# A graph layer on one core: one step of GpSimd's order in the first quad, and two steps of the end, are moved

## The chip, the core and the metric

The kernel runs on one core of a Trainium2 chip. The core has TensorE (matrix products, written to PSUM), VectorE, ScalarE and GpSimd (elementwise work), and SyncE, which here issues nearly all DMAs. Each engine works its own instructions in order; they meet only in semaphores. The metric is the device time of one launch in microseconds (us), lower is better. The program is written by hand, engine by engine; nothing reorders it.

## The reference

`x` has 128 graphs of 64 nodes with 128 features, `adj` the 64x64 weights of each graph. For every ordered pair of nodes (i, j) of a graph an edge network is computed, its outputs are summed over j with the weights, and a node network turns node and sum into an update:

```
w   = adjacency * (1 - eye(n))
h   = concat(slots_i, slots_j) @ We1 + be1            # per pair (i, j)
h   = (h - mean) * rsqrt(var + eps) * ge + bge        # layer norm over 128 features
e   = gelu(h) @ We2 + be2
msg = einsum('bij,bijd->bid', w, e)
out = slots + mlp(concat(slots, msg), Wn1, bn1, gn, bgn, Wn2, bn2)   # the same kind of network
```

All of it is fp32. We2 is applied after the weighted sum, so the per-pair work is a first product, a layer norm and a gelu.

## The kernel before

**Tiling.** A quad is four graphs (two pairs of graphs, `pair` 0 and 1); there are 32 quads, numbered 0 to 31. The edge work of a quad is 16 units of 8 tiles of 128 pairs x 128 features. Units 0 to 7 belong to the first pair of graphs, 8 to 15 to the second.

**A unit.** TensorE makes the normalised-but-unscaled edge values in one of three PSUM buffers (`u_product`, L809: two products of 512 columns, left operand `lsta`, right operand `gmov`). VectorE multiplies by the reciprocal deviation `rwa` (`scale`, L684, `z<-up,rwa`), ScalarE applies gelu (`edge_gelu`, L530), and TensorE sums over j with the edge weights (`weighted_sum`, L829, 32 products for four units, into the bank `msg`). `up` has three buffers, so TensorE can be at most three units ahead of VectorE.

**What a quad needs beforehand.** For quad k+2, during quad k: TensorE computes feature products (L765, L766), ScalarE copies them (`abT`, L473, L474), GpSimd squares them (`squares`, L337), TensorE forms the variances of all pairs (`variances`, L783), VectorE adds eps (`variance`, L612, writes `ve`) and makes a first guess of the reciprocal root (L618, writes `y`). GpSimd improves it by three Newton rounds (`newton`, L361 to L368, 12 operations, the last writes `r`). TensorE transposes `abG` (L772), ScalarE copies the result (`copy_ab`, L488, writes `ab`), and GpSimd splits it into a high and a low part (`split`, L344 and L346, writes `ab_hl`). SyncE stores `ab_hl` to DRAM (`store_products`, L236) and loads it back in the layout of `gmov` (`load_g`, L247 and L250, once per pair of graphs). During quad k+1 GpSimd makes the deviations (`deviations`, L381 to L387, write `s_hl`), which SyncE stores (L255) and loads as rows of `lsta` (`load_s`, L274). `r` is transposed (`transpose_r`, L789), copied, stored and loaded as `rwa` (L279, L284).

**What a quad needs afterwards.** The message sums are copied (`ms`, L502), transposed (`transpose_messages`, L838), copied (`mT`, L508), multiplied by the node weights (`node_hidden`, L845, L846), and VectorE adds a bias (`node_sum`, L666, writes `hpre`), which GpSimd prepared (`node_bias`, L405, L408). ScalarE takes the squares' sums (L523), GpSimd forms `rstd` (L420, L422) and scales (`normalise`, L426, writes `n1`). One quad later TensorE transposes `n1` (`transpose_n1`, L852), ScalarE applies gelu (`node_gelu`, L514, writes `g2T`), TensorE makes the output product (`node_output`, L858, into the bank `p`), VectorE adds the residual (`finish`, L674, writes `outs`), and SyncE stores the output (L289).

**The order.** Each engine has a function `iteration(k)` that is called for k = 0 to 33 (34 calls; the last two only finish quads 30 and 31). It writes the order out by hand. GpSimd's is: squares of k+2, deviations and edge weights of k+1, node bias and residual of k-1, Newton of k+2, normalise of k-1, split of k+2. SyncE's is: `load_g(k, 1)`, `load_s(k, 1)`, the input of k+3, the deviations' store of k+1, the output of k-2, `load_g(k+1, 0)`, `load_s(k+1, 0)`, store and load of `r` for k+1, and last `store_products(k+2)`. `load_g(k, 1)` waits until VectorE has done unit 15 of quad k-1 (it overwrites that quad's `gmov`). VectorE's `variance(k+2)` stands behind unit 5, its first guess behind unit 6; in quad 0 behind units 10 and 11. `variance(k)` waits for the deviations of quad k-1, since those read `ve`.

At the end, iteration 32 of TensorE transposes `n1` of quad 30, makes the last four units' weighted sums of quad 31, then quad 30's output product, and then goes on with quad 31's messages. These transposes wait for `out_done` of quad 30, because both use the bank `p`.

Of the kernel before, what the change touches and what calls it, by code (L numbers as in the profile page):

```python
# [10 lines left out]
ALU = mybir.AluOpType  # L11
# [3 lines left out]
B, N, D = 128, 64, 128  # L15
PAIRS = B // 2
QUADS = PAIRS // 2
EPS = 1e-5
UNITS = 16
# [22 lines left out]
WN_A, WN_B, WE2T, BE2_BC, BN1_R, BN2_R, WN2, GN_C, BGN_C = 0, 128, 256, 384, 512, 640, 768, 896, 897  # L42
# [51 lines left out]
def build(nc, xw, w1_in, w2_in, const_in, select_in, out):  # L94
    ctx = ExitStack()
    with ctx:
# [235 lines left out]
        def _(pool):  # L332
# [84 lines left out]
            def normalise(k):  # L417

                pool.wait_ge(var_done, k.count())
                nc.gpsimd.tensor_tensor(vpe[:], var[:], eps[:], ALU.add).then_inc(pool_rstd, 1)  # L420
                pool.wait_ge(pool_rstd, k.count())
                nc.gpsimd.tensor_tensor(rstd[:], vpe[:], minus_half[:], ALU.pow).then_inc(rstd_done, 1)  # L422
                pool.wait_ge(rstd_done, k.count())
                if (k - 1).exists():
                    pool.wait_ge(n1T_full, (k - 1).count())
                nc.gpsimd.tensor_tensor(n1[:], hpre[:], rstd[:].unsqueeze(2).to_broadcast([128, 2, D]),  # L426
                                        ALU.mult).then_inc(n1_done, 1)
# [18 lines left out]
            def iteration(k):  # L446
                if (k + 2).exists():
                    squares(k + 2)
                if (k + 1).exists():
                    deviations(k + 1)  # L450
                    select_weights(k + 1)
                if (k - 1).exists():
                    if k.c == 1:
                        pool.wait_ge(fold_done, 1)
                    node_bias(k - 1)
                    residual(k - 1)
                if (k + 2).exists():
                    newton(k + 2)
                if (k - 1).exists():
                    normalise(k - 1)  # L460
                if (k + 2).exists():
                    split(k + 2)

            schedule(iteration)
# [133 lines left out]
        def _(dve):  # L598
# [62 lines left out]
            def node_sum(k):  # L661
                dve.wait_ge(h_full, k.count())
                dve.wait_ge(vb_done, k.count())
                if (k - 1).exists():
                    dve.wait_ge(n1_done, (k - 1).count())
                nc.vector.tensor_tensor(hpre[:].rearrange("q a f -> q (a f)"), p[:, 0:256],  # L666
                                        vb[:].rearrange("q a f -> q (a f)"), ALU.add).then_inc(h_read, 1)

            def finish(k):
                dve.wait_ge(y_full, k.count())  # L670
                dve.wait_ge(xb_done, k.count())
                if (k - 2).exists():
                    dve.wait_ge(out_stored[k.ring(2)], (k - 2).slot_count(2))
                nc.vector.tensor_tensor(outs[:, k.ring(2)].rearrange("q a f -> q (a f)"), p[:, 0:256],  # L674
                                        xb[:, k.ring(2)].rearrange("q a f -> q (a f)"), ALU.add).then_inc(out_done, 1)

            def scale(k, u):
# [61 lines left out]
            def iteration(k):  # L739
                for u in range(UNITS):  # L740
# [13 lines left out]
                        first_guess(k + 2)  # L754
                    if u == 10 and (k - 1).exists():
                        node_sum(k - 1)

            schedule(iteration)

        @block.tensor  # L760
        def _(pe):
# [90 lines left out]
                    last = nc.tensor.transpose(p[:, 128 * a:128 * a + 128], n1[:, a], ident)  # L852
                last.then_inc(n1T_full, 1)

            def node_output(k):
                pe.wait_ge(g2_done, k.count())
                for a in range(2):
                    last = nc.tensor.matmul(p[:, 128 * a:128 * a + 128], g2T[:, a], w2[:, WN2:WN2 + D],  # L858
                                            start=True, stop=True)
                last.then_inc(y_full, 1)  # L860

# [32 lines left out]
            def iteration(k):  # L894
# [22 lines left out]
                def products_within(r):  # L917
# [9 lines left out]
                    if r == 1:  # L927
                        if two:
                            pe.wait_ge(abG_done, (k + 2).count())
                        if k.c == 0:  # L930
                            fold_weights()
                        if old.exists():
                            node_output(old)
                        if two and k.c:
                            variances(k + 2, p[:, 256:384])
# [15 lines left out]
                for r in range(ROUNDS):  # L951
# [13 lines left out]
                    if r >= 1 and k.exists():  # L965
                        weighted_sum(k, r - 1)
                    elif r == 0 and prev.exists():
                        weighted_sum(prev, 3)

            schedule(iteration)  # L970
# [66 lines left out]
```

## Time and profile before

| | |
|---|---|
| time, 3 runs | 695.42 us median (694.18 to 695.55) |
| profiled execution | 695.3 us, its span 693.1 us |
| TensorE products | 670.1 us busy, 97% |
| TensorE weight loads | 537.4 us, 78% |
| VectorE | 646.3 us, 93% |
| ScalarE | 643.8 us, 93% |
| GpSimd | 463.4 us, 67% |
| DMA | 106.01 MB moved, mean 153 GB/s |

The span is the time from the first to the last instruction of the profiled execution; the launch time contains some 2 us around it. A busy share is an average over a start, 32 quads of about 20 us and an end. TensorE's products are pipelined and their ends are modelled, so its 97% is a share of time with a product under way. The granted clock is the share of TensorE's full clock (2.4 GHz) that the chip granted in a stretch; 0.50 is the lower level of 1.2 GHz.

### The profile page before, as it was taken

The page shows a single profiled execution, that of the slowest core. Times are in us where ns is not written, and L with a number is a line of the kernel's source. Part 1 is how long each engine was busy: PE and PEld are TensorE (multiplying, and loading weights), DVE is VectorE, ACT ScalarE, POOL GpSimd, SP SyncE. Part 2 cuts the span into 40 slices and gives each one's busy share as a digit, 9 for nine tenths or more (in the row PEclk, how much of TensorE's full clock was granted, in tenths as well). Part 3 has the DMA queues.
Part 4 walks back from the last instruction along what each step waited for, and adds up shares of the span by engine and source line. Part 5 has one row for each costly group of instructions (what it writes and reads, how often), then busy time and mean ns, then how long its engine had stood idle before and what let it go on. Part 6 is the DMA issues. An engine that isn't in the chain of part 4 may idle for free.

```text
span 693.1 us, 25705 instructions
## 1 busy us (share of the span) xinstructions
PE 670.1 (97%) x10822; PEld 537.4 (78%) x10822; DVE 646.3 (93%) x690; ACT 643.8 (93%) x967; POOL 463.4 (67%) x825
## 2 busy tenths in 40 slices
PE   7798999999999999999999999999999999999995
PEld 5576888888888788888878887878888888887763
DVE  6896999999999999999999999999999999999992
ACT  6886999999999999999999999999999999999993
POOL 2756677668777667867767786766687777668312
PEclk9898999999999999999999999999999999999997
DMA  5736767666766766676766577676567757655620
GB/s 182 190 95 149 169 146 185 154 150 142 181 171 148 178 149 145 155 183 150 170 161 152 147 164 182 144 181 155 149 145 174 180 140 185 156 149 125 158 65 17
DMA packets 176387, 106.01 MB, mean 153 GB/s; under 512 B 54928, under 2 KB 165520, under 8 KB 176272
## 3 DMA queue, kind: packets, MB, share of 16 engines
q1 hardware_dynamic: 174688, 104.04, 62.1%
q8 instruction: 86, 1.41, 0.9%
q10 hardware_dynamic: 1584, 0.33, 0.2%
q14 instruction: 29, 0.24, 0.1%
HBM read 72.89 MB, written 31.46 MB: 151 GB/s over the span
## 4 chain that ended last, share of the span: by engine, by line
PE 85%; DVE 6%; DMA 4%; issue 1%; POOL 1%; ACT 1%; SPq 1%; POOLq 0%; ACTq 0%; DVEq 0%
PE up L809 34%; PE msg L829 31%; DVE z L684 5%; PE p L783 3%; PE p L858 2%; PE p L845 2%; PE p L846 2%; PE p L772 2%; PE p L765 2%; PE p L766 2%; PE p L852 2%; PE p L838 2%; DMA store_r<-rT 1%; DMA gmov<-store_ab 1%; DMA rwa<-store_r 1%
## 5 line engine op out<-in xcount | busy, mean ns | idle before, releaser
L684 DVE TENSOR_TENSOR z<-up,rwa 128x1024 f32<-128x1024 f32 x512 | 595.7, 1217 | 27.5 <-PE up L809 23.5
L530 ACT ACTIVATE g<-z 128x1024 f32<-128x1024 f32 x512 | 528.8, 1064 | 24.1 <-DVE z L684 15.7
L809 PE MATMUL up<-gmov,lsta 114*128 114x512 f32 x1024 | 317.1, 428 | 9.4 <-issue 3.4
L829 PEld LDWEIGHTS msg<-g,wsel 128*32 128x32 f32 x8192 | 218.1, 110 | 46.9 <-issue 35.5
L829 PE MATMUL msg<-g,wsel 128*32 128x129 f32 x8192 | 253.1, 275 | 0.3 <-ACT g L530 0.3
L809 PEld LDWEIGHTS up<-gmov,lsta 114*128 114x128 f32 x1024 | 180.5, 197 | 59.5 <-issue 19.8
L337 POOL TENSOR_TENSOR sq<-abT 128x512 f32<-128x512 f32 x31 | 32.3, 1042 | 125.2 <-ACT abT L474 110.9
L362 POOL TENSOR_TENSOR nt<-nt,ve 128x128 f32<-128x128 f32 x93 | 43.0, 462 | 7.3
L361 POOL TENSOR_TENSOR nt<-y 128x128 f32<-128x128 f32 x93 | 37.2, 400 | 15.9 <-DVE y L618 11.1
L363 POOL TENSOR_TENSOR nt<-newton_c,nt 128x128 f32<-128x128 f32 x93 | 37.2, 400 | 7.3
L346 POOL TENSOR_TENSOR ab_hl<-ab,ab_hl 128x512 fp32r<-128x512 f32 x31 | 40.3, 1299 | 2.5
L396 POOL TENSOR_TENSOR wsel<-xin,const 128x512 f32<-128x512 f32 x32 | 35.6, 1112 | 2.8 <-PE msg L829 2.8
L366 POOL TENSOR_TENSOR y<-y,nt 128x128 f32<-128x128 f32 x62 | 28.7, 463 | 4.9
L405 POOL TENSOR_TENSOR vb<-v_r,ms 128x256 f32<-128x256 f32 x32 | 19.8, 617 | 15.3 <-ACT ms L502 15.3
L383 POOL TENSOR_TENSOR s_hl<-ve,r 128x128 fp32r<-128x128 f32 x62 | 27.6, 467 | 0.0
L387 POOL TENSOR_TENSOR s_hl<-std,s_hl 128x256 fp32r<-128x256 f32 x31 | 22.7, 733 | 4.7 <-POOL s_hl L383 0.4
L845 PE MATMUL p<-wc,mT 128*128 128x128 f32 x128 | 25.3, 279 | 0.6 <-ACT mT L508 0.6
L408 POOL TENSOR_TENSOR vb<-vb,w 128x256 f32<-128x256 f32 x32 | 23.8, 743 | 2.5
L846 PE MATMUL p<-w_h,xin 128*128 128x128 f32 x128 | 25.2, 280 | 0.0
L845 PEld LDWEIGHTS p<-wc,mT 128*128 128x128 f32 x128 | 22.3, 195 | 3.4 <-ACT mT L508 0.8
L478 ACT ACTIVATE abG<-p,ge_c 128x256 f32<-128x256 f32 x32 | 24.3, 760 | 0.5 <-ACT rT L495 0.5
L422 POOL TENSOR_TENSOR rstd<-vpe,minus_half 128x2 f32<-128x2 f32 x32 | 22.4, 701 | 2.5
(113 smaller groups left out, 660.3 us busy)
## 6 DMA issues: line engine op xcount, KB each, us to landing
gmov<-store_ab SPq DMA_DIRECT2D x63, 512.0 KB, 5.4
store_ab<-ab_hl SPq DMA_DIRECT2D x32, 512.0 KB, 3.6
gmov<-store_ab SPq DMA_DIRECT2D x63, 256.0 KB, 5.7
xin<-in_xw SPq DMA_DIRECT2D x32, 320.0 KB, 5.9
lsta<-store_s SPq DMA_DIRECT2D x128, 64.0 KB
store_s<-s_hl SPq DMA_DIRECT2D x31, 256.0 KB, 3.5
out_x<-outs SPq DMA_DIRECT2D x32, 128.0 KB, 2.6
rwa<-store_r SPq DMA_DIRECT2D x32, 64.0 KB, 1.9
```

Of the source, the lines that this page charges most:

```text
L337: nc.gpsimd.tensor_tensor(sq[:], abT[:], abT[:], ALU.mult).then_inc(sq_done, 1)
L346: nc.gpsimd.tensor_tensor(ab_hl[:, :, :, 1], ab[:], ab_hl[:, :, :, 0].bitcast(F32), ALU.subtract).then_inc(lo_done, 1)
L361: step(nc.gpsimd.tensor_tensor(nt[:, 0], y[:], y[:], ALU.mult))
L362: step(nc.gpsimd.tensor_tensor(nt[:, 1], nt[:, 0], ve[:], ALU.mult))
L363: step(nc.gpsimd.tensor_tensor(nt[:, 0], newton_c[:, n:n + 1].unsqueeze(2).to_broadcast([128, 2, N]), nt[:, 1], ALU.subtract))
L396: nc.gpsimd.tensor_tensor(wsel[k.ring(2)][:, :, 0:4].rearrange("q (a t) p -> q a t p", a=2), w.unsqueeze(3).to_broadcast([128, 2, 64, 4]), ...
L530: nc.scalar.activation(g[:, slot, :, 0:D], z[:, slot], ACT.Gelu).then_inc(g_done, 1)
L684: nc.vector.tensor_tensor(z[:, u % Z_RING], up[k.unit(u) % U_RING][:], rv.unsqueeze(2).to_broadcast([128, TILES, D]), ALU.mult).then_inc(z ...
L809: last = nc.tensor.matmul(up[n % U_RING][:, 4 * par:4 * par + 4, :].rearrange("q t f -> q (t f)"), selector[:, h], gmov[pair][0:K_ROWS, 2 ...
L829: last = nc.tensor.matmul(msg[32 * c:32 * c + 32, 0:D + 1], ws[:, at0:at0 + 32], g[:, u % Z_RING, tile, 0:D + 1], start=(u % 8 == 0 and tl ...
L845: nc.tensor.matmul(o, mT[:, a], wc[:], start=True, stop=False)
L846: last = nc.tensor.matmul(o, xin[:, k.ring(X_RING), a, XT:XT + 128], w_h[:], start=False, stop=True)
```

## The change

Three places.

1. GpSimd's iteration 0: `split(2)` is called ahead of `newton(2)` instead of behind it. All other iterations keep their order.
2. TensorE's iteration 32: the output product of quad 30 stands ahead of the last weighted sums instead of behind them, and is written to the third buffer of `up`, whose last reader is unit 13 of quad 31. VectorE's `finish(30)` reads it there.
3. The scaling of quad 31's `hpre` by `rstd` is done by VectorE (`last_scaling`) instead of GpSimd.

```diff
@@ normalise (GpSimd)
                 nc.gpsimd.tensor_tensor(rstd[:], vpe[:], minus_half[:], ALU.pow).then_inc(rstd_done, 1)
+                if not (k + 1).exists():
+                    return
                 pool.wait_ge(rstd_done, k.count())
@@ iteration (GpSimd)
                     residual(k - 1)
+                if k.c == 0:
+                    split(k + 2)
                 if (k + 2).exists():
                     newton(k + 2)
                 if (k - 1).exists():
                     normalise(k - 1)
-                if (k + 2).exists():
+                if k.c and (k + 2).exists():
                     split(k + 2)
@@ VectorE
+            def last_scaling(k):
+                dve.wait_ge(rstd_done, k.count())
+                dve.wait_ge(n1T_full, (k - 1).count())
+                nc.vector.tensor_tensor(n1[:], hpre[:], rstd[:].unsqueeze(2).to_broadcast([128, 2, D]),
+                                        ALU.mult).then_inc(n1_done, 1)
+
             def finish(k):
+                src = up_flat[2] if k.c == QUADS - 2 else p
...
-                nc.vector.tensor_tensor(outs[:, k.ring(2)].rearrange("q a f -> q (a f)"), p[:, 0:256],
+                nc.vector.tensor_tensor(outs[:, k.ring(2)].rearrange("q a f -> q (a f)"), src[:, 0:256],
...
                     if u == 10 and (k - 1).exists():
                         node_sum(k - 1)
+                        if k.c == QUADS:
+                            last_scaling(k - 1)
@@ TensorE
-            def node_output(k):
+            def node_output(k, dst=p):
                 pe.wait_ge(g2_done, k.count())
...
-                        if old.exists():
+                        if old.exists() and k.c != QUADS:
                             node_output(old)
...
                     elif r == 0 and prev.exists():
+                        if k.c == QUADS:
+                            pe.wait_ge(z_done, prev.unit_count(UNITS - 3))
+                            node_output(old, up_flat[2])
                         weighted_sum(prev, 3)
```

GpSimd in iteration 0, before. `nt`, `y` and `r` are Newton's, `ab_hl` is written by the split, `sq` by the squares of quad 3, which begin iteration 1:

```order
L361 TENSOR_TENSOR nt<-y 128x128 [waits newton_step]
L362 TENSOR_TENSOR nt<-nt,ve 128x128 [waits newton_step]
L363 TENSOR_TENSOR nt<-newton_c,nt 128x128 [waits newton_step]
L368 TENSOR_TENSOR r<-y,nt 128x2x32x2 [waits rT_full,newton_step]
L344 CAST ab_hl<-ab 128x4x128 [waits ab_stored,ab_done]
L346 TENSOR_TENSOR ab_hl<-ab,ab_hl 128x4x128 [waits hi_done]
L337 TENSOR_TENSOR sq<-abT 128x512 [waits v_full,abT_done]
L381 TENSOR_TENSOR std<-ve,r 128x128 [waits s_stored,r_done]
```

The same place on GpSimd now, from the edge weights (`wsel`) of quad 1 on:

```order
L387 TENSOR_TENSOR s_hl<-std,s_hl 128x2x128 [waits s_hi_done,std_done]
L396 TENSOR_TENSOR wsel<-xin,const 128x128x4 [waits x_in1]
L344 CAST ab_hl<-ab 128x4x128 [waits ab_stored,ab_done]
L346 TENSOR_TENSOR ab_hl<-ab,ab_hl 128x4x128 [waits hi_done]
L361 TENSOR_TENSOR nt<-y 128x128 [waits y_done]
L362 TENSOR_TENSOR nt<-nt,ve 128x128 [waits newton_step]
L363 TENSOR_TENSOR nt<-newton_c,nt 128x128 [waits newton_step]
L366 TENSOR_TENSOR y<-y,nt 128x128 [waits newton_step]
```

The two operations of the split have moved past the twelve of Newton, which are followed directly by the squares of quad 3.

TensorE at the end of the program, before (`n` is `n1`; the 32 products into `msg` are the last weighted sums of quad 31, `p<-w,g2T` is the output product of quad 30):

```order
L829 MATMUL msg<-g,wsel 32x129 x32
L852 MATMUL p<-const,n 128x128 x2
L829 MATMUL msg<-g,wsel 32x129 x32
L858 MATMUL p<-w,g2T 128x128 x2
L838 MATMUL p<-const,ms 128x128 x2
L845 MATMUL p<-wc,mT 128x128
```

And now (the file is 13 lines longer there, so L829 is L842, L852 is L865, L858 is L871, L838 is L851, and L845 is L858):

```order
L842 MATMUL msg<-g,wsel 32x129 x32
L865 MATMUL p<-const,n 128x128 x2
L871 MATMUL up<-w,g2T 128x128 x2
L842 MATMUL msg<-g,wsel 32x129 x32
L851 MATMUL p<-const,ms 128x128 x2
L858 MATMUL p<-wc,mT 128x128
```

The output product has moved from behind the last 32 sum products to in front of them, and writes `up` instead of `p`.

## Rows read from the trace of the kernel before

**Rows 1.** The page: busy us of each engine, share of the span, instructions.

```profile
PE 670.1 (97%) x10822; PEld 537.4 (78%) x10822; DVE 646.3 (93%) x690; ACT 643.8 (93%) x967; POOL 463.4 (67%) x825
```

**Rows 2.** Chain of waits, 40 to 60 us: start us, us, what.

```profile
49.39 0.63 SPq L247
...
50.06 6.64 DMA gmov<-store_ab
56.70 1.94 issue
```

**Rows 3.** Timeline of GpSimd, 40 to 52 us: start us, us, operation, [idle before].

```profile
40.99 0.40 POOL L361 TENSOR_TENSOR nt<-y 128x128 f32<-128x128 f32 x1 [7.55 <-DVE y L618]
...
46.95 0.61 POOL L344 CAST ab_hl<-ab 128x512 fp32r<-128x512 f32 x1
47.64 1.31 POOL L346 TENSOR_TENSOR ab_hl<-ab,ab_hl 128x512 fp32r<-128x512 f32 x1
48.91 1.05 POOL L337 TENSOR_TENSOR sq<-abT 128x512 f32<-128x512 f32 x1
...
51.37 0.74 POOL L387 TENSOR_TENSOR s_hl<-std,s_hl 128x256 fp32r<-128x256 f32 x1
```

**Rows 4.** Timeline of VectorE, quads 0 to 3.

```profile
40.99 9.24 DVE L684 TENSOR_TENSOR z<-up,rwa 128x1024 f32<-128x1024 f32 x8
...
52.71 0.28 DVE L612 TENSOR_SCALAR ve<-p 128x128 f32<-128x128 f32 x1
...
59.87 3.49 DVE L684 TENSOR_TENSOR z<-up,rwa 128x1024 f32<-128x1024 f32 x3 [4.06 <-PE up L809]
...
71.74 4.62 DVE L684 TENSOR_TENSOR z<-up,rwa 128x1024 f32<-128x1024 f32 x4 [0.19 <-PE up L809]
...
81.12 4.68 DVE L684 TENSOR_TENSOR z<-up,rwa 128x1024 f32<-128x1024 f32 x4
...
91.98 4.62 DVE L684 TENSOR_TENSOR z<-up,rwa 128x1024 f32<-128x1024 f32 x4 [0.19 <-PE up L809]
```

**Rows 5.** Timeline of ScalarE, SyncE's queue and TensorE, 41 to 62 us.

```profile
41.88 0.59 ACT L488 COPY ab<-p 128x512 f32<-128x512 f32 x1
42.09 0.34 SPq L284 DMA_DIRECT2D rwa<-store_r  x1
...
50.79 0.34 PE L783 MATMUL p<-abT 128*64 128x64 f32 x4
...
54.95 0.27 PE L789 MATMUL p<-const,r 128*128 128x128 f32 x1
...
58.64 2.90 PE L809 MATMUL up<-gmov,lsta 114*128 114x512 f32 x6 [3.42 <-issue]
```

**Rows 6.** One slice: width, busy by engine (x count), granted clock, DMA share, GB/s.

```profile
57.00:58.00 1.00, 0.00 (x0) 0.00 (x0) 0.00 (x0) 0.00 (x0) 0.84 (x3) 0.87 1.07 264
```

**Rows 7.** Timeline of the end, 676 to 688 us.

```profile
676.74 1.97 PE L829 MATMUL msg<-g,wsel 128*32 128x129 f32 x64
...
678.64 0.44 PE L852 MATMUL p<-const,n 128*128 128x128 f32 x2
...
679.29 0.54 ACT L514 ACTIVATE g2T<-p,w 128x256 f32<-128x256 f32 x1
...
681.41 0.71 PE L858 MATMUL p<-w,g2T 128*128 128x128 f32 x4
681.55 0.27 ACT L502 COPY ms<-msg 128x129 f32<-128x129 f32 x1 [0.77 <-PE msg L829]
...
682.16 0.42 DVE L674 TENSOR_TENSOR outs<-p,xb 128x256 f32<-128x256 f32 x1 [2.74 <-PE p L858]
...
682.64 0.44 PE L838 MATMUL p<-const,ms 128*128 128x128 f32 x2 [0.52 <-DVE outs L674]
...
687.08 0.61 POOL L426 TENSOR_TENSOR n<-hpre,rstd 128x256 f32<-128x256 f32 x1
```

**Rows 8.** Waits between 110 and 660 us: us in total, times, longest.

```profile
POOL sq L337 <- ACT abT L474: 102.8, 26, 4.7
```

## What I expect, and why

> **What bounds the kernel now.** I read the busy shares first. TensorE is busy for 97% of the span, VectorE and ScalarE for 93%, GpSimd for 67% [rows 1]: two engines move nearly in step, and GpSimd has room. An edit can then pay only where both TensorE and VectorE stand still, or at the two ends. So I read the waits along the time axis next. The one long hole is in quad 1, in front of its unit 8: VectorE's product there starts at 59.87 after 4.06 us idle, TensorE's at 58.64 after 3.42 us [rows 4, 5]. Third, the chain of waits through that hole: it runs back from TensorE over 1.94 us of "issue", a `gmov` load of 6.64 us, SyncE's issue of it at 49.39 [rows 2], and from there to GpSimd. On GpSimd the Newton steps of quad 2 run from 40.99 to 46.95 and only then the split (46.95 to 48.95) [rows 3]. SyncE's queue is in order, and the store of quad 2's split products stands in front of the loads for quad 1's second pair. So these loads wait for a split that waits behind Newton, although the copy that feeds the split had ended at 41.88 + 0.59 = 42.47 [rows 5]. Last, the end of the span [rows 7], where one small operation follows another across engines.
>
> **The head: GpSimd's split ahead of Newton.** The split is two operations, 0.61 and 1.31 us, together 2.00 with the gap [rows 3]. From 42.5 it ends at 44.5 instead of 48.95, and the store goes out at 44.55. Ahead of the store stands only the load of quad 1's `rwa`, issued at 42.09 [rows 5]. The load behind the store has a wait of its own: VectorE's unit 15 of quad 0. The row of eight products begins at 40.99 with unit 12 and takes 9.24 us, 1.155 each [rows 4], so unit 15 ends near 45.65. The load goes out at 45.7 instead of 49.39 [rows 2], 3.7 us earlier. The one for the selector weights `lsta` behind it moves as much. The trace gives no landing for `lsta`; TensorE's start at 58.64 bounds it from above. With 3.7 off, all has landed by 54.95.
>
> What is late next? TensorE would be ready at 54.95 + 0.27 = 55.22, the end of the r transpose in front of unit 8 [rows 5]. But Newton of quad 2 now begins at 44.6, not 40.99. It takes 5.96 us, so r is ready at 50.6 (the transpose wants it at 54.95: covered). Behind Newton stands the squares operation of quad 3, which started at 48.91 [rows 3]; it now starts at about 50.57, 1.66 later. From there everything on GpSimd in quad 1 is 1.66 us late. Two engines wait for that:
> TensorE's variance products of quad 3 started at 50.79 [rows 5]; they want the squares, which end at 50.57 + 1.05 = 51.62. So TensorE stands for some 0.9 us and reaches unit 8 at 55.22 + 0.9 = 56.1.
> VectorE's variance of quad 3 started at 52.71 [rows 4]; it wants the deviations of quad 2, which ended at 51.37 + 0.74 = 52.11 and now end at 53.77. VectorE starts it at 53.8, 1.1 late, with units 6 and 7 queued behind it. Unit 7 ended at 59.87 - 4.06 = 55.81; now 56.9.
> TensorE's unit 8 from 56.1 is full 0.7 later, at 56.8, so the two delays lie beside each other and VectorE starts unit 8 at 56.9. Before it was 59.87: 2.95 us gained. The uncovered lateness costs 1.1 of the 4.06. The landing at 54.95 is hidden by 1.1 us.
>
> The hole costs more than its length. In it TensorE's granted clock fell (0.87 of full in the slice 57 to 58, so to the lower level, 1.2 GHz, within it [rows 6]), and the first six products behind it take 2.90 us [rows 5]. From unit 8 to quad 2's first unit VectorE needed 71.74 - 59.87 = 11.87 us. In quad 2 the same stretch begins at 81.12 + 1.17 = 82.29 and ends at 91.98: 9.69 us [rows 4]. If TensorE stays busy, these 2.18 us go as well. Head: 2.95 + 2.18 = 5.1 us. The ends: 6.2 if no delay appears (4.06 + 2.18), 2.9 if the second half keeps its length.
>
> Further on: GpSimd's lateness ends in quad 2, since it idles for 102.8 / 26 = 3.95 us in front of the squares of each quad [rows 8], more than 1.66. The loads of quad 2's first pair go out behind unit 7 as always.
>
> **The end: quad 30's output product.** Before, TensorE transposed n1 of quad 30 at 678.64 and went straight on with the last sums (units 12 to 14), while ScalarE finished a gelu and started quad 30's node gelu at 679.29. Behind the sums stood the output product (681.41), VectorE's finish (682.16, 0.42), and at 682.64 the transposes of quad 31's messages [rows 7]. Now the product stands ahead of the sums and waits for the node gelu, which ends at 679.29 + 0.54 = 679.83; the last 32 sum products are queued behind it. So: 679.9, the product 0.5 to 0.7 (0.71 is its whole record), the four units of sums 1.97, hand-over 0.07, the copy of the sums 0.27, hand-over 0.05: the transposes start at 682.8 to 683.0, against 682.64. The finish no longer stands in that path, but TensorE's idle time while it waits for the gelu costs more than it gives back: +0.2 to +0.4, I take +0.35. Below nothing it can come out only if the gelu were ready at once, which the row of 679.29 excludes: the product would then be 0.8 earlier, -0.45. The free bank costs no wait of its own: its last reader is VectorE's unit 13, which the last sums need anyway. The store of quad 30's output goes out earlier and nothing is behind it.
>
> **The end: VectorE scales the last node values.** GpSimd's operation takes 0.61 us from 687.08 [rows 7]. VectorE's of this size is not in the trace with both operands in SBUF; the nearest row, of 128x256 out of PSUM, takes 0.42. Bounds: 0.28 (the variance's row, 128x128 [rows 4]) to 0.61; I take 0.42 and the same hand-over: -0.2 (between -0.3 and 0). VectorE has nothing else to do there, and behind the scaling only its own last finish is queued.
> The Trainium skill's page GPSIMD Engine Reference (3.1 Elementwise) measures GpSimd at 1.96 times VectorE's time for an fp32 `tensor_tensor`; by that ratio the operation would take 0.31 and the gain be 0.3. The row of 0.42 gives less, and decides until the operation is seen; the sum would move by 0.1.
>
> **Sum**, against the profiled execution (695.3 us, span 693.1; the median of the runs shown is 695.42): -5.1 + 0.35 - 0.2 = -4.95, so 690.4.
>
> **Rivals.**
> *The clock falls all the same.* The new order makes two new holes in TensorE's work, 0.9 us in quad 1 and 0.8 us ahead of the last sums. If the first brings the 1.2 GHz level, the second half of quad 1 keeps its 11.87 us: head 2.95, time 692.6. If the second does, the 0.5 + 1.9 us of work behind it take up to twice as long: 690.4 + 2.4 = 692.8. Against: the fall in the long hole came more than 2 us into it [rows 6], and TensorE is dense before both.
> The Trainium skill's TensorE: Matmul & The Clock Gate (A second HAM failure mode: psum-queue depth-cycling) says that frequent small idles between groups of matmuls can make the clock go down and up; by that rule this rival is live, by the row of the long hole it is not likely.
> *The loads take longer.* They need at most 58.64 - 49.39 = 9.25 us from the issue. The hiding ends at 56.1 - 45.7 = 10.4 us. If they needed 12, unit 8 would be at 57.7 and the time at 692.0. For it: nothing but that the store's size is not small beside them; against: the store now goes out 1.1 us ahead of the load, no longer right in front of it.
> *Unit 8 waits for something that doesn't move.* The 1.94 us of "issue" [rows 2] hide what ended last. If it were tied to neither load, the head gives nothing: 695.3 + 0.15 = 695.5. This is also the case in which the change doesn't do what it says.
> *Slower: GpSimd never makes up its lateness.* Then VectorE's variance is 1.1 us late in each of the 30 quads: -5 + 33, some 723 us. It decides once GpSimd idles less per quad than it is late (3.95 against 1.66 [rows 8]).
>
> **Numbers.** Forecast 690.4 (own range 689.4 to 691.4) 0.70; the clock falls 0.12, 692.7; longer loads 0.10, 692.0; nothing from the head 0.05, 695.5; lateness stays 0.03. The runs shown lie 0.2% apart (694.18 to 695.55), and that, 1.4 us, is about what can be told from no change. Faster by more: 0.92; within: 0.05; slower: 0.03. The range leaves out the last two cases: 689.0 to 692.9.
>
> **What would show it.** Right: `ab_hl` at about 42.5 and 43.2; SyncE's first `gmov` load of that group at 45.7; squares at 50.6 with a wait of TensorE's variance products for GpSimd near 0.9; VectorE's `ve` at 53.8; unit 8 on VectorE near 56.9, quad 2's first unit at 66.6, full clock throughout 50 to 68; at the end (all 5.1 earlier) transposes of the messages 4.2 to 4.4 us behind those of n1 rather than 4.0, and the scaling on VectorE in 0.42. Wrong: an idle stretch of TensorE over 1 us in front of unit 8, a granted clock of 0.5 in quad 1, or an interval between the first units of quads 2 and 3 other than 20.24.

## The result, and the profile after

| | median | runs | profiled execution | span |
|---|---|---|---|---|
| before | 694.18 us | 690.83 to 695.55, 5 runs | 695.3 us | 693.1 us |
| changed | 687.04 us | 686.93 to 689.95, 5 runs | 687.04 us | 685.2 us |

The ratio is 0.9911, 95% interval 0.9882 to 0.9941: the changed kernel is 4 to 8 us faster. The forecast was 690.4 us (689.0 to 692.9), so the sign held and the measured time lies below the range. The forecast drop of 4.95 us lies inside the interval of the measured one. What was wrong was the point it was taken from, and how far runs scatter: six further runs of the same kernel (e4_again, below) have a median of 689.58 us, inside the range. The rest of this part shows where the differences lie.

The busy line of the page after, to be held against [rows 1]:

```profile
PE 665.7 (97%) x10822; PEld 534.4 (78%) x10822; DVE 645.9 (94%) x691; ACT 642.9 (94%) x967; POOL 462.5 (67%) x824
```

TensorE is busy for 4.4 us less with the same 10,822 products, and the mean granted clock of the execution is 0.992 instead of 0.985: time at the lower clock is gone. VectorE has one instruction more, GpSimd one less: the scaling.

The timeline of the changed kernel in quad 1 (start us, us, engine, line, operation; in square brackets the idle time ahead and what ended it) answers to [rows 3 to 5]. Line numbers of TensorE are 13 higher than before, those of VectorE and ScalarE 4 to 11 (L684 is L695, L612 is L616, L618 is L622, L488 is L492):

```profile
38.90 9.24 DVE L695 TENSOR_TENSOR z<-up,rwa 128x1024 f32<-128x1024 f32 x8
39.80 0.59 ACT L492 COPY ab<-p 128x512 f32<-128x512 f32 x1
40.45 0.62 POOL L344 CAST ab_hl<-ab 128x512 fp32r<-128x512 f32 x1 [7.12 <-ACT ab L492]
41.15 1.30 POOL L346 TENSOR_TENSOR ab_hl<-ab,ab_hl 128x512 fp32r<-128x512 f32 x1
42.40 0.40 POOL L361 TENSOR_TENSOR nt<-y 128x128 f32<-128x128 f32 x1
42.47 0.36 SPq L236 DMA_DIRECT2D store_ab<-ab_hl  x1
...
43.55 0.63 SPq L247 DMA_DIRECT2D gmov<-store_ab  x1
...
48.39 1.04 POOL L337 TENSOR_TENSOR sq<-abT 128x512 f32<-128x512 f32 x1
...
49.57 0.34 PE L796 MATMUL p<-abT 128*64 128x64 f32 x4 [0.79 <-POOL sq L337]
...
51.71 0.29 DVE L616 TENSOR_SCALAR ve<-p 128x128 f32<-128x128 f32 x1 [1.00 <-POOL s_hl L387]
...
53.05 0.26 DVE L622 TENSOR_SCALAR y<-ve 128x128 int32<-128x128 int32 x1
...
53.23 4.76 DVE L695 TENSOR_TENSOR z<-up,rwa 128x1024 f32<-128x1024 f32 x4
...
53.75 1.64 PE L822 MATMUL up<-gmov,lsta 114*128 114x512 f32 x6
...
64.16 4.62 DVE L695 TENSOR_TENSOR z<-up,rwa 128x1024 f32<-128x1024 f32 x4 [0.18 <-PE up L822]
```

The trace is ahead by 2.09 us already in its first row: unit 12 of quad 0 starts at 38.90, before at 40.99 [rows 4], and no changed instruction has run by then (the split, the first of them, starts at 40.45). Counted from there, all is as forecast: the split straight behind ScalarE's copy, the loads 4.65 us behind unit 12 (before 8.40), a wait of TensorE for GpSimd's squares (0.79, forecast 0.9), one of VectorE for the deviations (1.00, forecast 1.1), and no wait at unit 8. Quad 2's first unit starts 25.26 us behind unit 12, before 30.75.

The granted clock stays whole. Before, it was 0.87 in the slice of [rows 6] and 0.50 in the next (columns: stretch, width, busy by engine with counts, clock, DMA share, GB/s). One slice of the kernel before:

```profile
58.00:59.00 1.00, 0.36 (x1) 0.39 (x2) 0.00 (x0) 0.00 (x0) 0.84 (x3) 0.50 1.22 230
```

The changed kernel:

```profile
50.00:55.00 5.00, 5.00 (x94) 4.12 (x91) 3.94 (x6) 4.07 (x8) 4.78 (x8) 1.00 0.36 88
55.00:60.00 5.00, 5.00 (x85) 4.21 (x83) 5.00 (x6) 4.71 (x10) 4.22 (x11) 1.00 0.83 184
```

The end, to be held against [rows 7]:

```profile
670.92 0.44 PE L865 MATMUL p<-const,n 128*128 128x128 f32 x2
671.55 0.55 ACT L518 ACTIVATE g2T<-p,w 128x256 f32<-128x256 f32 x1
...
672.25 0.68 PE L871 MATMUL up<-w,g2T 128*128 128x128 f32 x4 [0.89 <-ACT g2T L518]
672.86 1.97 PE L842 MATMUL msg<-g,wsel 128*32 128x129 f32 x64
...
674.89 0.27 ACT L506 COPY ms<-msg 128x129 f32<-128x129 f32 x1 [1.84 <-PE msg L842]
...
675.31 0.41 PE L851 MATMUL p<-const,ms 128*128 128x128 f32 x2 [0.48 <-ACT ms L506]
...
678.94 0.70 POOL L422 TENSOR_TENSOR rstd<-vpe,minus_half 128x2 f32<-128x2 f32 x1
679.67 0.42 DVE L676 TENSOR_TENSOR n<-hpre,rstd 128x256 f32<-128x256 f32 x1 [1.81 <-POOL rstd L422]
680.15 0.44 PE L865 MATMUL p<-const,n 128*128 128x128 f32 x2 [2.76 <-DVE n L676]
```

From transposes to transposes it takes 675.31 - 670.92 = 4.39 us instead of 4.00: the product ahead of the sums costs 0.39. The scaling takes 0.42 on VectorE, and from the end of rstd to TensorE's transposes it takes 0.51 instead of 0.75 (687.00 to 687.75 before).

To see where the 7.9 us of span went, I cut it at three points that every trace has: unit 12 of quad 0, quad 2's first unit on VectorE, and TensorE's transposes of quad 30's n1. All later traces are cut in the same way; the table (in us; each kernel is explained in the next part) is the core of what follows. "Split first" marks kernels with the first part of the change.

| kernel | split first | start to unit 12 | unit 12 to quad 2 | quad 2 to n1 | n1 to the end | span |
|---|---|---|---|---|---|---|
| before | no | 40.99 | 30.75 | 606.90 | 14.46 | 693.1 |
| changed | yes | 38.90 | 25.26 | 606.76 | 14.28 | 685.2 |
| e1_head_only | yes | 39.24 | 25.26 | 609.79 | 14.41 | 688.7 |
| e2_product_only | no | 39.06 | 31.05 | 608.88 | 14.81 | 693.8 |
| e3_scaling_only | no | 40.46 | 30.56 | 606.98 | 14.20 | 692.2 |
| e4_again | yes | 39.05 | 25.64 | 608.92 | 14.29 | 687.9 |
| e5_between | yes | 40.73 | 25.31 | 608.07 | 13.49 | 687.6 |
| e6_filled_hole | no | 38.75 | 29.33 | 609.89 | 14.23 | 692.2 |
| e7_filled_start | no | 39.96 | 29.32 | 606.97 | 14.25 | 690.5 |
| e8_all | yes | 39.98 | 25.30 | 603.80 | 13.62 | 682.7 |
| e9_short_newton | yes | 39.08 | 24.60 | 608.58 | 14.54 | 686.8 |
| e10_r_first | yes | 41.57 | 25.29 | 603.90 | 14.54 | 685.3 |
| e11_between_r_first | yes | 40.27 | 25.28 | 604.08 | 13.77 | 683.4 |
| e12_old_r_first | no | 39.30 | 27.94 | 603.97 | 14.49 | 685.7 |

### The profile page after: what moved, and what is told of

It is laid out like the page before. It is cut to its first block, busy times and chain, and to the rows that moved or that the text cites. A ratio compares the mean times of both kernels' runs of the same rounds, so it can differ in the third digit from the quotient of the medians.

```text
span 685.2 us, 25706 instructions
## 1 busy us (share of the span) xinstructions
PE 665.7 (97%) x10822; PEld 534.4 (78%) x10822; DVE 645.9 (94%) x691; ACT 642.9 (94%) x967; POOL 462.5 (67%) x824
## 4 chain that ended last, share of the span: by engine, by line
PE 83%; DVE 7%; DMA 5%; issue 1%; SPq 1%; POOL 1%; ACT 1%; POOLq 0%; ACTq 0%; DVEq 0%
PE up L822 34%; PE msg L842 31%; DVE z L695 5%; PE p L796 3%; DMA store_r<-rT 2%; PE p L871 2%; PE p L858 2%; PE p L859 2%; PE p L785 2%; PE p L778 2%; PE p L779 2%; PE p L865 2%; PE p L851 2%; DMA rwa<-store_r 1%; SPq L274 1%
## 5 line engine op out<-in xcount | busy, mean ns | idle before, releaser
L695 DVE TENSOR_TENSOR z<-up,rwa 128x1024 f32<-128x1024 f32 x512 | 595.5, 1217 | 18.9 <-PE up L822 14.2
L842 PEld LDWEIGHTS msg<-g,wsel 128*32 128x32 f32 x8192 | 217.5, 110 | 45.5 <-issue 35.3
L842 PE MATMUL msg<-g,wsel 128*32 128x129 f32 x8192 | 252.1, 275 | 0.0
L858 PE MATMUL p<-wc,mT 128*128 128x128 f32 x128 | 24.8, 275 | 0.6 <-ACT mT L512 0.6
L482 ACT ACTIVATE abG<-p,ge_c 128x256 f32<-128x256 f32 x32 | 24.2, 755 | 0.5 <-ACT rT L499 0.5
L858 PEld LDWEIGHTS p<-wc,mT 128*128 128x128 f32 x128 | 21.8, 191 | 3.3 <-ACT mT L512 0.8
```

The lines of the kernel that those rows point to most:

```text
L695: nc.vector.tensor_tensor(z[:, u % Z_RING], up[k.unit(u) % U_RING][:], rv.unsqueeze(2).to_broadcast([128, TILES, D]), ALU.mult).then_inc(z ...
L842: last = nc.tensor.matmul(msg[32 * c:32 * c + 32, 0:D + 1], ws[:, at0:at0 + 32], g[:, u % Z_RING, tile, 0:D + 1], start=(u % 8 == 0 and tl ...
L858: nc.tensor.matmul(o, mT[:, a], wc[:], start=True, stop=False)
```

## The experiments

### Each part alone, and the changed kernel again

**e1_head_only**: the kernel before with nothing but the first part.

```diff
+                if k.c == 0:
+                    split(k + 2)
                 if (k + 2).exists():
                     newton(k + 2)
...
-                if (k + 2).exists():
+                if k.c and (k + 2).exists():
                     split(k + 2)
```

> Only the first part of the change: quad 2's split ahead of its Newton steps. Theory: nearly the whole gain is this. From VectorE's product of unit 12 of quad 0 to its first of quad 2 the trace shows 25.3 us as in the changed kernel, against 30.75 before; the median lies 5 to 6 us under that of the kernel before taken beside it. Rival (the gain came from elsewhere, at the end or by chance in the start): under 3 us off, or the interval is not 25.3.

Measured: 690.27 us median of 8 runs (688.69 to 691.09), ratio 0.9956 (0.9939 to 0.9973). From unit 12 to quad 2's first unit it takes 25.26 us, to the hundredth that of the changed kernel. By the interval the median is 2 to 4 us down, not the 5 to 6 expected. Against the trace of the kernel before, this trace gains 5.5 us in the second column of the table and loses 2.9 us in the third, where nothing was changed. That the old order does not lose as much in each execution (e12_old_r_first, below) may be the rest of the miss.

**e2_product_only**: the kernel before with only the output product ahead of the last sums.

```diff
                     elif r == 0 and prev.exists():
+                        if k.c == QUADS:
+                            pe.wait_ge(z_done, prev.unit_count(UNITS - 3))
+                            node_output(old, up_flat[2])
                         weighted_sum(prev, 3)
```

> Only the second part: quad 30's output product ahead of the last sums. Theory: TensorE waits 0.8 us for the node gelu, and from the transposes of quad 30's n1 to those of quad 31's messages it takes 4.35 to 4.4 us against 4.00; time 0.3 to 0.4 us longer, which is under what rounds can tell. Rival (the finish off the path is a gain): that interval is under 4.0.

Measured: 695.71 us (692.86 to 697.96, 12 runs), ratio 1.0022 (1.0002 to 1.0041). From transposes to transposes 683.38 - 678.99 = 4.39 us, and TensorE's row has the wait for the gelu:

```profile
680.32 0.68 PE L859 MATMUL up<-w,g2T 128*128 128x128 f32 x4 [0.89 <-ACT g2T L514]
```

This part is a loss of 0.39 us by the trace. The timed runs say 0.1 to 2.8 us longer, of which the trace accounts for the 0.39 alone.

**e3_scaling_only**: the kernel before with only the scaling on VectorE (`last_scaling` and the early return on GpSimd, as in the diff of the change).

> Only the third part: VectorE scales the last node values. Theory: from the end of rstd to TensorE's transposes 0.5 us against 0.75; the time 0.2 to 0.25 us shorter, under what rounds can tell. Rival (a part of the change at the end is worth a microsecond): 1 us or more shorter from the transposes of quad 31's messages to the end.

Measured: 693.32 us (691.29 to 697.04, 12 runs), ratio 0.9997 (0.998 to 1.0013). rstd ends at 686.36 and the transposes start at 686.87, 0.51 us behind, as in the changed kernel: 0.24 gained, which the timed runs can't show.

**e4_again**: the changed kernel, once more.

> The changed kernel itself, once more. Theory (the 2.1 us by which its trace was ahead at unit 12 of quad 0 are the state of TensorE's clock in the start, not the change): that point lies anywhere between 38.9 and 41.0 us in this trace and in those of the other kernels of this set, whether or not they hold the change, and the times of each kernel scatter over 2 to 4 us. Rival (the change itself moves the start): it is at 38.9 here and at 41.0 in every kernel with the old order.

Measured: 689.58 us (688.55 to 691.42, 6 runs), ratio 0.9949 (0.9929 to 0.9968). The same code was 687.04 in the first measurement. Unit 12 of quad 0 is at 39.05 here, at 39.24 with the head only, and at 39.06 and 40.46 in two kernels with the old order; over all fourteen traces it lies between 38.75 and 41.57, in both orders. The rival falls: the 2.09 us of the first comparison are not the change's. Most of them, 1.33 us, go with TensorE's granted clock. Slices of quad 0, one microsecond each, first of the kernel before, then of the changed one:

```profile
30.00:31.00 1.00, 0.90 (x5) 0.90 (x6) 1.00 (x2) 1.00 (x3) 1.00 (x3) 0.72 1.03 230
31.00:32.00 1.00, 1.00 (x4) 0.81 (x3) 1.00 (x1) 1.00 (x2) 0.86 (x3) 0.50 0.98 208
32.00:33.00 1.00, 1.00 (x10) 0.33 (x13) 1.00 (x4) 1.00 (x2) 1.00 (x2) 0.50 0.28 69
```

```profile
30.00:31.00 1.00, 1.00 (x9) 0.50 (x11) 1.00 (x2) 1.00 (x2) 1.00 (x4) 1.00 0.85 168
31.00:32.00 1.00, 1.00 (x41) 1.00 (x44) 1.00 (x4) 1.00 (x2) 0.86 (x2) 1.00 0.34 88
```

In both TensorE had stood idle for 0.3 to 0.6 us three times just before, and in one of them the clock went to the 1.2 GHz level for three microseconds (from unit 0 to unit 12: 15.78 us against 14.45), in the other it did not. The remaining 0.76 us were lost before unit 0, in the first products of all: twelve of them take 5.49 us in one and 4.67 in the other. The profile shows a clock of 1.00 there in both, so why is open.

The third column of e4_again is 2.2 us longer than in the first trace of the same code. Its waits, beside those of the first trace (who waited for whom: us in total, times, longest), first e4_again, then the changed kernel:

```profile
DVE z L695 <- DMA rwa<-store_r: 6.2, 7, 1.7
```

```profile
DVE z L695 <- DMA rwa<-store_r: 4.5, 7, 1.3
```

The load of `rwa` is issued when the store of r has landed (for one such pair in e4_again, at 98.67 us, the chain of waits has 3.97 us for the store and then 3.66 for the load), and the store is issued behind four DMAs of the next quad's `gmov` and `lsta`. It lands just in time or up to 1.7 us late, and VectorE then stands at a quad's first unit.

### Taking the scatter away, and the end once more

**e10_r_first**: the changed kernel; SyncE issues the store of r ahead of those four.

```diff
                 if (k + 1).exists():
+                    store_rT(k + 1)
                     load_g(k + 1, 0)
                     load_s(k + 1, 0)
-                    store_rT(k + 1)
                     load_r(k + 1)
```

> The changed kernel with one DMA issue of SyncE moved in each quad: the store of r goes out ahead of the loads of gmov and lsta for the next quad's first pair, no longer behind them. Theory (the scatter of 606.8 to 609.8 us between quad 2's first unit and the end's transposes comes from VectorE's waits for the load of rwa, 5 to 10 per run): none of these waits is left, that stretch is 604 to 607 us in every trace, and the median is 1 to 3 us under the changed kernel's. Rival (they come from DMA traffic whatever the order): the waits stay at 3 us or more in total, or gmov is waited for instead.

Measured: 686.07 us (684.51 to 687.13, 5 runs), ratio 0.9873 (0.9851 to 0.9895). VectorE never waits for `rwa`, nor TensorE for `gmov` from quad 2 on. What is left of VectorE's idle time at its units there are short waits for TensorE:

```profile
DVE z L695 <- PE up L822: 11.6, 59, 0.4
```

The third column is 603.90 us, though the start of this trace was the slowest of all (41.57).

**e12_old_r_first**: the same move in the kernel before.

> The kernel before, with only the store of r moved ahead of the next quad's loads. Theory (VectorE's waits for rwa are the scatter and 3 us of the time, whether or not the change is in): from quad 2's first unit to the end's transposes 603.8 to 604.2 us, the median 3 to 4 us under that of the kernel before. Against the changed kernel with the same move (ratio 0.9873) the difference is then the change without that scatter: 5 to 6 us. Rival (the move pays only with the split moved): under 1.5 us.

Measured: 690.48 us (687.89 to 692.94, 10 runs), ratio 0.9946 (0.9929 to 0.9963); third column 603.97 us. So the traces with the waits for `rwa` are 3 to 6 us longer in that column, whether or not the change is in. Against each other by their ratios, 0.9873 / 0.9946 = 0.9927: with the `rwa` waits gone the change is worth 5.1 us, the forecast's size. The two intervals together leave 3 to 7 us, and the medians differ by 4.4.

Its trace, which is that of the fastest of its ten runs, held a surprise. TensorE stands for 3.29 us ahead of unit 8, nearly as long as before (3.42), and the clock does not fall:

```profile
54.00:55.00 1.00, 0.00 (x0) 0.00 (x0) 0.11 (x1) 0.99 (x2) 0.85 (x2) 1.00 0.98 188
55.00:56.00 1.00, 0.00 (x0) 0.00 (x0) 0.00 (x0) 0.20 (x1) 0.85 (x2) 1.00 1.16 228
56.00:57.00 1.00, 0.16 (x1) 0.19 (x2) 0.00 (x0) 0.00 (x0) 0.85 (x2) 1.00 0.95 245
57.00:58.00 1.00, 1.00 (x5) 0.85 (x6) 0.41 (x1) 0.00 (x0) 0.86 (x2) 1.00 1.19 271
```

From unit 8 to quad 2 it takes 67.24 - 57.59 = 9.65 us, not 11.87. In the other kernels of the old order it takes 11.78, 11.98 and 10.94 (e2, e3, e7). So the old order loses between 2.7 and 5.8 us in its second column, execution by execution (27.94 to 31.05 against 25.3). The kernels with the split first have 25.3, apart from e4_again with 25.64 (a wait of 1.45 us for `rwa` in quad 1 is in it) and e9_short_newton. That this differs between executions, and not only between kernels, has support in the ten runs of e12_old_r_first itself: at a mean granted clock of 0.991 one took 687.89 us, at 0.982 another 692.94. Their traces were not kept, so where the clock was low in them is not shown.

**e6_filled_hole**: the kernel before; `fill` issues products of a constant with itself.

```diff
+                            if k.unit(u) == 24:
+                                pe.wait_ge(z_done, k.unit_count(u - U_RING))
+                                fill(up_flat[0][:, 0:128], 22)
                             u_product(k, u)
```

> The kernel before with 22 extra products of 128 columns ahead of unit 8 of quad 1, while TensorE waits there for its loads; they compute nothing that is used. Theory (the hole costs its length and, by the clock, 2.2 us more behind it): VectorE's wait in front of unit 8 stays near 4 us, the granted clock stays at 1.00, and from unit 8 to quad 2's first unit it takes 9.7 to 9.9 us, not 11.87; from unit 12 of quad 0 to quad 2's first unit 28.5 to 28.8. Rival (the second half is long because rings and loads have to fill again): 11 us or more from unit 8.

Measured, a single run: 694.29 us. From unit 8 to quad 2's first unit 68.08 - 58.42 = 9.66 us at a clock of 1.00: the second half is long by the clock alone, and the rival (rings and loads that fill again) falls. The hole itself grew, from 4.06 to 4.87 us on VectorE, and the second column is 29.33, not the 28.5 to 28.8 expected: 22 products took 5.08 us, twice what I had reckoned (each is two records of 0.11), and unit 8 followed them without a wait.

```profile
52.84 5.08 PE L870 MATMUL up<-const 128*128 128x128 f32 x44
...
57.67 1.64 PE L809 MATMUL up<-gmov,lsta 114*128 114x512 f32 x6
...
58.42 1.23 DVE L684 TENSOR_TENSOR z<-up,rwa 128x1024 f32<-128x1024 f32 x1 [4.87 <-PE up L809]
```

**e7_filled_start**: the kernel before with eighteen such products in the start.

```diff
             variances(Quad(1), p[:, 256:384])
+            fill(msg[:, 0:128], 10)
             pe.wait_ge(gmov_const, 1)
...
+                        if k.c == 0 and u in (4, 5, 6):
+                            fill(msg[:, 0:128], (2, 2, 4)[u - 4])
```

> The kernel before with eighteen extra products of 128 columns in TensorE's idle stretches of the start (ten behind the variances of quad 1, two, two and four ahead of units 4, 5 and 6 of quad 0); they compute nothing that is used. Theory (two thirds of the 2.1 us by which the changed kernel's trace was ahead before any changed instruction ran are TensorE's clock in quad 0): the granted clock is 1.00 from 24 to 36 us, unit 12 of quad 0 starts at 39.0 or earlier, the median lies 0.5 to 1.5 us under that of the kernel before. Rival (that clock falls or stays by chance whatever TensorE does there): unit 12 still between 38.9 and 41.0 and the median the same.

Measured: 695.47 us (692.65 to 696.93, 12 runs), ratio 1.0016 (0.9999 to 1.0034). The clock is 1.00 from 24 to 36 us as expected, yet unit 12 starts at 39.96 and the median has not moved. From unit 0 to unit 12 it takes 14.91 us, less than 15.78 but not 14.45. The filling does not stand in the way: the first sums start 6.49 us behind unit 0, in the changed kernel 6.48. Behind them TensorE waits 0.41 us for a load of `lsta`:

```profile
34.18 1.64 PE L809 MATMUL up<-gmov,lsta 114*128 114x512 f32 x6 [0.41 <-DMA lsta<-store_s]
```

As an improvement it is nothing.

**e5_between**: the changed kernel with the output product between the sums of units 14 and 15.

```diff
                 for u in range(ROUND * r, ROUND * r + ROUND):
+                    if k.c == QUADS - 1 and u == UNITS - 1:
+                        pe.wait_ge(z_done, k.unit_count(UNITS - 3))
+                        node_output(k - 1, up_flat[2])
                     pe.wait_ge(g_done, k.unit_count(u))
```

> The changed kernel with quad 30's output product moved once more: into the last sums, between those of unit 14 and those of unit 15. Theory (what the product cost was TensorE's wait for the node gelu, and the hole it fits into is the wait for ScalarE's last edge gelu): from the transposes of quad 30's n1 to those of quad 31's messages 3.2 to 3.4 us, against 4.39 with the product ahead of all sums and 4.00 before; the time about 1 us under the changed kernel's. Rival (the copy of the sums and what follows bounds it anyway): 3.9 us or more.

Measured: 688.73 us (686.77 to 691.02, 6 runs), ratio 0.9916 (0.9892 to 0.9939). From transposes to transposes 677.71 - 674.11 = 3.60 us, 0.2 more than expected and 0.79 under the changed kernel's 4.39. The rows show why it fits: the sums of units 12 to 14 run while ScalarE works at the node gelu, and the product while it works at the last edge gelu.

```profile
674.48 1.53 PE L845 MATMUL msg<-g,wsel 128*32 128x129 f32 x48
674.75 0.55 ACT L518 ACTIVATE g2T<-p,w 128x256 f32<-128x256 f32 x1
675.20 1.05 ACT L534 ACTIVATE g<-z 128x1024 f32<-128x1024 f32 x1
675.94 0.71 PE L874 MATMUL up<-w,g2T 128*128 128x128 f32 x4
676.58 0.66 PE L845 MATMUL msg<-g,wsel 128*32 128x129 f32 x16
```

The timed runs have the `rwa` waits in them and can't tell this from nothing; only the trace can.

**e8_all and e11_between_r_first**: the product between the sums and the store of r first, with and without the filled start.

> All three together in the changed kernel: product between units 14 and 15, filled start, store of r first. Theory: the parts add, some 4 us under the changed kernel and 8 to 9 under the kernel before (ratio 0.988), scatter under 1.5 us. Rival (what one gives the other takes): not faster than the best of the three alone.

> The changed kernel with the product between units 14 and 15 and the store of r first, without the filled start. Theory (the filled start gives nothing): the same median as with it, 684.3 to 685.5. Rival (it gave the steadiness): a higher median, 685.5 or more, with a scatter over 1.5 us.

Measured: e8_all 684.85 us (684.61 to 685.09, 4 runs), ratio 0.986 (0.9837 to 0.9882); e11_between_r_first 685.07 us (683.58 to 685.31, 5 runs), ratio 0.9858 (0.9836 to 0.988). The filled start gives nothing to the median here either; the runs spread over 0.5 us with it (four runs) and 1.7 us without (five), too few to tell whether it steadies them. Either kernel is faster than the changed one; the simpler e11_between_r_first is the version to keep. The 4 us expected of e8_all over the changed kernel came to 2.2 against its first median and to 4.7 against its second (689.58), since that median itself moves from one set of runs to the next.

### What is left of the hole

**e9_short_newton**: the changed kernel; quad 2's Newton has two rounds instead of three, so quad 2's deviations are a little less exact.

```diff
-                for n in range(3):
+                for n in range(1 if k.c == 2 else 0, 3):
```

> The changed kernel with one of the three Newton rounds of quad 2 left out (four GpSimd operations, 2.05 us). Theory (what is left of the hole is GpSimd's lateness, 1.0 us on VectorE): VectorE's wait for the deviations in quad 1 is gone and from unit 12 of quad 0 to quad 2's first unit it takes 24.2 to 24.5 us, not 25.3. Rival (the loads are the next bound right behind it): VectorE's wait goes, and a wait of TensorE in front of unit 8 takes its place; 24.8 us or more.

Measured, a single run: 688.64 us; unit 12 to quad 2 in 24.60 us, 0.7 under the changed kernel's. VectorE no longer waits for the deviations, and TensorE does not wait for `gmov` at unit 8. What comes next is a wait of VectorE for TensorE:

```profile
50.81 0.28 DVE L616 TENSOR_SCALAR ve<-p 128x128 f32<-128x128 f32 x1
...
52.40 1.21 DVE L695 TENSOR_TENSOR z<-up,rwa 128x1024 f32<-128x1024 f32 x1
...
54.03 3.49 DVE L695 TENSOR_TENSOR z<-up,rwa 128x1024 f32<-128x1024 f32 x3 [0.42 <-PE up L822]
```

So GpSimd's lateness costs 0.7 us in the changed kernel, not 1.0. The measured value lies between what I expected (24.2 to 24.5) and the rival's 24.8, but the rival's mechanism, a wait for the loads, does not show.

## Why the difference came as forecast and the time did not

**The step that failed: the sum's base.** "Sum, against the profiled execution (695.3 us, span 693.1; the median of the runs shown is 695.42)". The drop was subtracted from one execution, whose start and hole were near the slow end. Two more runs of the kernel before came at 692.17 and 690.83 and its median fell to 694.18; its 57 runs beside the experiments have a median of 694.14. Its trace reached unit 12 at 40.99, the changed kernel's at 38.90, with all fourteen between 38.75 and 41.57. Those 2.09 us stand in front of every changed instruction. Without them the trace of the changed kernel would have been at 689.1, inside the range. The other part is the sample: the five runs that were forecast have a median of 687.04, the six of e4_again 689.58, all eleven 689.03. From 694.14 the forecast drop of 4.95 leads to 689.2. That the first five fell below the range, and that the next six fell inside it, is luck either way; their intervals (4 to 8 us and 2 to 5 us of drop) overlap.

**The same step, its range.** "The runs shown lie 0.2% apart (694.18 to 695.55), and that, 1.4 us, is about what can be told from no change." This took three runs for the scatter. Over the runs beside all experiments the kernel before takes between 690.48 and 697.53, 1% apart. Three sources were measured: the start up to unit 12 (a spread of 2.8 us; the clock in quad 0 is 1.33 of the 2.09 between the two traces compared, the rest is open), whether the clock falls in the hole of quad 1 (2.2 us), and the waits for `rwa` (603.8 to 604.1 without them, 606.8 to 609.9 with them). A part of the first could have been read beforehand: the slices of quad 0 at a clock of 0.50 were in the trace of the kernel before, but I read only those behind the hole.

**The head, forecast -5.1, measured -5.49** (30.75 to 25.26). The order of the steps, the three hand-overs and both new waits came as written. Unit 8 gained 3.36 us where 2.95 were forecast (15.52 us behind unit 12 instead of 18.88; unit 8 starts at 54.42, one product behind unit 7 at 53.23). The missing term is VectorE's first guess of quad 3: 0.64 us before, 0.26 now. The second half gave 2.13 (forecast 2.18). What the forecast did not say is that this second half does not come each time: e12 has the hole and not the fall. The forecast took the fall of one trace as certain. The head is worth 2.7 to 5.8 us by execution, and 5.1 is near its upper end.

**The rivals.** The clock did not fall in either new hole (0.79 and 0.89 us). TensorE did not wait for the loads, which were issued at 43.55 and had landed by 53.75, within 10.2 us. Before, unit 8 did wait for the loads: with them issued earlier the wait is gone. GpSimd made up its lateness within quad 2: it was idle for 2.89 us ahead of its squares of quad 4 (at 67.18).

**The end, forecast +0.35 and -0.2.** Measured +0.39 and -0.24. The last transposes and their hand-over took 0.24 less (680.15 to 680.63 against 687.75 to 688.47), because the clock was still whole at 680; in e3, e10 and e11 it was not, though TensorE had been idle for the same 2.75 to 2.76 us, so this too differs between executions, for a reason that stays open. The VectorE scaling at 0.42 decides between the two figures of the prediction: by the 1.96 of the Trainium skill's GPSIMD Engine Reference (3.1 Elementwise) the estimate would have been 0.31, and the row of the nearest shape was the better guide.

**From quad 2 on, forecast 0.** 606.76 against 606.90, but by luck: this stretch scatters by 3 us in kernels that do not differ there. The prediction named no source of it, and it is larger than both edits of the end. One of its signs of being wrong did appear: the first units of quads 2 and 3 are 84.57 - 64.16 = 20.41 us apart, not 20.24. It was meant to show GpSimd's lateness, but what is in it is a wait of VectorE for `rwa`, 0.35 us; in e10_r_first, without that wait, it is 20.24.

## What to carry to other kernels

A forecast from one trace is a forecast of a difference: before giving it as a time, read how long the stretches that the edit does not touch take in each run shown, and put their scatter into the range. A short stage of one engine that a queue in order waits for belongs in front of a long one that nobody waits for yet, and the price is read from who stands behind the long one. A step put ahead of other work on the last path is free only if its operand is ready: place it in a hole that exists already, here the wait for the last gelu.

## What the runs showed of the hardware

**The length of an idle stretch of some 3 us does not decide whether TensorE's clock falls.** With the old order it fell to the 1.2 GHz level at idle stretches of 3.07 us (e7), 3.12 (e3), 3.42 (before) and 3.80 (e2), and stayed at 2.4 GHz through 3.29 us in e12_old_r_first. At the end of the program it fell or stayed at the same 2.75 to 2.76 us. What does decide is open. The fall costs 2.1 to 2.3 us in the half quad behind it (11.78 to 11.98 against 9.65), and 1.3 in e7, where it came only as the products went on.

**VectorE's first guess waits for GpSimd.** The operation `y<-ve` is a `tensor_scalar` of 128x128 in SBUF. It takes 0.22 to 0.23 us where no GpSimd operation is under way. In the traces of the kernel before and of the changed one, 46 of its 62 records are longer (0.26 to 0.78 us); a GpSimd operation is under way as each of these starts, and each ends 0.07 to 0.10 us behind that operation. In the kernel before, quad 2:

```profile
80.39 0.73 POOL L414 TENSOR_TENSOR xb<-xin,w 128x256 f32<-128x256 f32 x1
80.51 0.70 DVE L618 TENSOR_SCALAR y<-ve 128x128 int32<-128x128 int32 x1
```

It ends at 81.21, GpSimd's at 81.12. In the changed kernel's quad 1 it starts at 53.05 and ends at 53.31, with GpSimd's `vb` ending at 52.60 + 0.63 = 53.23. The difference of 0.64 and 0.26 in the first guess of quad 3 is 0.38 us, nearly all of the 0.41 by which unit 8 came earlier than forecast. The Trainium skill's SBUF — State Buffer (Who interferes with whom) states that a VectorE operation in a two-port mode, which `tensor_scalar` can enter, and GpSimd take turns at one port pair and that the later one waits for the whole instruction; the rows agree.

**Small DMAs behind large ones.** The store of r holds 64 KB. Issued behind 768 KB of `gmov` loads it delayed `rwa` enough to stop VectorE 5 to 11 times in a run; issued in front of them it stopped it never. The two transfers together did not become shorter: the medians are 4.4 us for the store and 1.9 for the load behind the loads, 1.8 and 4.3 in front of them (e10_r_first). What is gained is that the store is issued 0.3 us behind ScalarE's copy of r, and no longer 2.6 us behind it (97.76 against 97.46 + 0.27 in e10, 97.64 against 94.81 + 0.27 in the changed kernel).
